# A written-out order for the first fifteen chunks of the Mixture, an early load of the first Mamba weights, and another opening

**Profile.** One profiled execution on the slowest core, in us unless ns is written; L12 is line 12 of the kernel. 1 busy time (PEld: TensorE's weight loads), 2 busy tenths in 40 slices (PEclk: granted clock), 3 DMA queues, 4 the chain that ended last, 5 costly groups with the idle time before them and its releaser, 6 DMA issues. The chain is left out here.

```text
span 667.4 us, 10186 instructions; the slowest of 8 cores (661.8 to 667.4 us)
## 1 busy us (share of the span) xinstructions
PE 610.9 (92%) x3321; PEld 391.9 (59%) x3321; DVE 510.3 (76%) x851; ACT 441.5 (66%) x1063; POOL 382.5 (57%) x351
## 2 busy tenths in 40 slices
PE   5899999899899989969999998998999889999997
PEld 3677788433334333447778865766675647765765
DVE  1887887659995999578878777878795557955875
ACT  4577777577636856266778864885695647954865
POOL 1579999239953798055999966433531125314413
PEclk9999999979999999999999999999999999999999
DMA  6940000300000000110000011300000000000000
GB/s 156 320 152 0 1 2 0 86 0 1 1 0 0 1 0 0 48 64 0 1 1 1 1 61 67 112 3 0 1 2 2 21 0 1 2 2 0 2 2 17
DMA packets 4307, 18.91 MB, mean 28 GB/s; under 512 B 1056, under 2 KB 1696, under 8 KB 2848
## 3 DMA queue, kind: packets, MB, share of 16 engines
q1 hardware_dynamic: 4256, 18.27, 8.6%
HBM read 18.01 MB, written 0.26 MB: 27 GB/s over the span
## 5 line engine op out<-in xcount | busy, mean ns | idle before, releaser
L591 POOL TENSOR_TENSOR hlm<-hm,hhm 128x512 fp32r<-128x512 f32 x90 | 123.7, 1375 | 1.7 <-ACT hhm L546 1.6
L539 ACT ACTIVATE sgm<-banks 128x512 f32<-128x512 f32 x92 | 54.9, 597 | 48.6 <-PE banks L464 48.4
L460 PE MATMUL banks<-xhm,wghm 128*128 128x512 f32 x184 | 74.7, 406 | 9.5 <-DVEq L314 6.3
L318 DVE TENSOR_TENSOR gum<-banks,sgm 128x512 f32<-128x512 f32 x88 | 60.5, 688 | 24.6 <-ACT sgm L539 24.3
L1060 POOL TENSOR_TENSOR dBu_mamba<-dtu_mamba,Bs_mamba 128x1024 f32<-128x1024 f32 x30 | 70.2, 2360 | 6.6 <-ACT Bs_mamba L897 3.3
L464 PE MATMUL banks<-xlm,wghm 128*128 128x512 f32 x184 | 73.6, 400 | 0.0
L461 PE MATMUL banks<-xhm,wglm 128*128 128x512 f32 x184 | 73.3, 398 | 0.0
L1104 DVE TENSOR_TENSOR_SCAN hs_mamba<-banks,dBu_mamba 128x1024 f32<-128x1024 f32 x32 | 72.2, 2278 | 0.2
L326 DVE TENSOR_TENSOR hm<-banks,gum 128x512 f32<-128x512 f32 x88 | 59.6, 681 | 8.1 <-POOL hlm L591 5.5
L802 PE MATMUL banks<-ffn_raw,ident 128*128 128x512 f32 x128 | 62.9, 617 | 1.0 <-DVE ffn_raw L1118 1.0
L546 ACT ACTIVATE hhm<-hm 128x512 fp32r<-128x512 f32 x92 | 57.5, 625 | 8.3 <-DVE hm L326 7.0
(11 more groups left out here) (267 smaller groups left out, 1496.7 us busy)
## 6 DMA issues: line engine op xcount, KB each, us to landing
expert_raw<-in_experts SPq DMA_DIRECT2D x7, 1152.0 KB, 15.7
ffn_raw<-in_ffn SPq DMA_DIRECT2D x2, 1813.0 KB, 7.2
rot<-in_consts SPq DMA_DIRECT2D x2, 1024.0 KB, 6.0
mamba_w<-in_mamba SPq DMA_DIRECT2D x2, 696.0 KB, 6.9
ffn_vec<-in_ffn SPq DMA_DIRECT2D x2, 262.5 KB, 23.6
expert_raw<-in_experts SPq DMA_DIRECT2D x2, 192.0 KB, 4.1
expert_raw<-in_experts SPq DMA_DIRECT2D x1, 384.0 KB, 6.1
cell_w<-in_cell SPq DMA_DIRECT2D x1, 321.5 KB, 2.9
```

Of the source, the lines that this page charges most:

```text
L318: dve.tensor_tensor(gu[:, q % EARLY, :], ps[:, 4 + q % 2, :], sg[:, q % 2, :], ALU.mult).then_inc(product.sem, 1)
L460: pe.matmul(ps[:, bank, :], lhsT=wgh[:, s, at:at + P], rhs=xh[:, :], start=True, stop=False)
L539: act.activation(sg[:, q % 2, :], ps[:, 2 + q % 2, :], ACT.Silu).then_inc(silu.sem, 1)
L591: pool.tensor_tensor(hl[:, j % RING, :], h[:, j % HRING, :], hh[:, j % RING, :].bitcast(F32), ALU.subtract).then_inc(low.sem, 1)
```

**Old kernel.**

- time, median of 3 runs: 668.32 us (668.12 to 670.14)
- profiled execution's own time: 669.18 us
- its span on the slowest core: 667.4 us (cores 661.8 to 667.4)
- granted TensorE clock, per core: 0.987 to 0.995
- PE busy (TensorE matmuls): 610.9 us, 92%
- PEld busy (TensorE weight loads): 391.9 us, 59%
- DVE busy (VectorE): 510.3 us, 76%
- ACT busy (ScalarE): 441.5 us, 66%
- POOL busy (GpSimd): 382.5 us, 57%
- DMA: 18.91 MB, mean 28 GB/s

**Reference program.**

```python
x = x + 0.5 * mixture(layernorm(x))        # phase m0
x = x + mamba(layernorm(x))                # phase n1, two layers
x = x + 0.5 * mixture(layernorm(x))        # phase m2, same weights
x = x + 0.5 * attention_ffn(layernorm(x))  # f3, two layers
x = x + cell(layernorm(x))                 # n4, c4
x = x + 0.5 * attention_ffn(layernorm(x))  # f5

def mixture(x):                            # x: 512 tokens x 128 on a core
    scores = sigmoid(x @ gate_w.T)         # 64 experts
    choice = scores + gate_bias            # 8 groups of 8 experts
    # group score: sum of its two highest; the 4 best groups stay
    # the 8 best experts of those; weights = scores / sum * 2.5
    rw = routing_weights(choice, scores)   # 512 x 64, zero where not chosen
    # every expert (width 88) is computed for every token and weighted
    routed = sum(rw[:, e] * ((silu(x @ Wg[e].T) * (x @ Wu[e].T)) @ Wd[e].T) for e in range(64))
    shared = (silu(x @ Sg.T) * (x @ Su.T)) @ Sd.T   # width 176
    return routed + shared
```

**Patch.**

- `FIRST_STEPS`: the first fifteen chunks of the Mixture are written out call by call on each engine, and the loop takes the rest. `hidden_high` and `hidden_low` are split, so that the parts of the down weights (`down_high`, `down_low`) stand as items of their own.
- In the loop two down products come in every third step, not in every second.
- `mamba_w0` is allocated ahead of the first Mixture and loaded behind its other loads; the second layer's weights are loaded in the norm, as before.
- The opening sends the identity on ScalarE's queue and X on SyncE's, sets the mean matrix with a memset, issues three groups of expert weights in the opening itself, loads the function table there, and runs seven products of zeros on TensorE.

```diff
 POOL_LOWS = EARLY + AHEAD
 LAG = 3
+FIRST_STEPS = 5
 HRING = 3
 
-EARLY_LOADS = 4
+OPENING_PRODUCTS = 7
+OPENING_LOADS, EARLY_LOADS = 3, 4
 FIRST_SPLIT = [26, 30, 34, 38]
...
-        n = 2 if (q - EARLY) % 2 and j + 1 < q else 1
+        n = 2 if (q - EARLY) % 3 == 2 and j + 1 < q else 1
         steps.append((q, list(range(j, j + n))))
         j += n
     return steps + [(None, [k]) for k in range(j, CHUNKS)]
...
         routed = [0]
-        steps = moe_schedule()
+        steps = moe_schedule()[FIRST_STEPS:]
 
         def set_of(j):
             return (j - SHARED) // SET_CHUNKS
...
                 tt(v[3], v[1], v[2], ALU.max)
+                gated(0)
...
                 tt(w[2], b[:, :, 0], b[:, :, 1], ALU.max)
+                gated(1)
...
                 tt(w[3], w[1], w[2], ALU.max)
...
                 tt(gsf, w[0], w[3], ALU.add)
-                gated(0)
...
+                gated(2)
...
-                gated(1)
+                gated(3)
...
                 then(dve.tensor_reduce(rank[:, :, :].rearrange("p t g -> p (t g)"),
...
-                gated(2)
+                gated(4)
...
-                gated(3)
+                gated(5)
...
                     then(dve.max(top[:, t, :], ta[:, t * E:(t + 1) * E]))
...
-                gated(4)
+                gated(6)
...
-                gated(5)
+                gated(7)
...
-                gated(6)
...
                 then(dve.tensor_reduce(tot[:, :], tat, AX_X, ALU.add))
...
+                gated(8)
...
                 then(dve.reciprocal(tot[:, :], tot[:, :]))
...
-                gated(7)
...
                 then(dve.tensor_copy(RW[:, :, 0:E], tat))
-                gated(8)
                 settle()
                 tt(RW[:, :, E:2 * E], tat, RW[:, :, 0:E].bitcast(F32), ALU.subtract)
+                gated(9)
+                gated(10)
                 dve.wait_ge(turned.sem, turned.at(1))
                 dve.tensor_copy(rT[:, :], ps[:, TURN, :]).then_inc(rcopied.sem, 1)
-                gated(9)
+                low_part(14)
+                weighted(2)
+                gated(11)
+                weighted(3)
+                gated(12)
+                weighted(4)
+                weighted(5)
+                weighted(6)
+                gated(13)
+                low_part(15)
+                low_part(16)
+                low_part(17)
+                weighted(7)
+                gated(14)
...
+                    else:
+                        pe.wait_ge(rcopied.sem, rcopied.at(1))
+                        pe.wait_ge(pr.spread_built, 1)
...
-                for q in range(EARLY):
-                    gates(q)
-                    if 0 <= q - 5 < SHARED:
-                        down_product(q - 5)
-
-                pe.wait_ge(scored.sem, scored.at(1))
-                pe.wait_ge(route.sem, route.at(routed[0]))
-                for t in range(NT):
-                    last = pe.transpose(ps[:, TURN, t * P:(t + 1) * P], RW[:, t, :].bitcast(F32), pr.ident[:, :])
-                last.then_inc(turned.sem, 1)
-
-                gates(EARLY)
-                pe.wait_ge(rcopied.sem, rcopied.at(1))
-                pe.wait_ge(pr.spread_built, 1)
-                for k in range(SETS - 1):
-                    spread(k)
...
+                routing_logits()
+                gates(0)
+                gates(1)
+                gates(2)
+                gates(3)
+                gates(4)
+                gates(5)
+                gates(6)
+                gates(7)
+                down_product(0)
+                gates(8)
+                gates(9)
+                gates(10)
+                down_product(1)
+                turn_weights()
+                gates(11)
+                spread(0)
+                gates(12)
+                spread(1)
+                gates(13)
+                down_product(2)
+                gates(14)
+                down_product(3)
+                spread(2)
+                down_product(4)
                 for q, js in steps:
-                    if q is not None and q > EARLY:
+                    if q is not None:
                         gates(q)
...
+                def down_high(j):
+                    if j >= RING:
+                        act.wait_ge(down.sem, down.at(j + 1 - RING))
+                    act.activation(wdh[:, j % RING, :], raw[:, j, 2 * P:3 * P], ACT.Copy).then_inc(wd_high.sem, 1)
+
                 def hidden_high(j):
...
                 act.activation(xh[:, :], XN[:, :], ACT.Copy).then_inc(parts.sem, 1)
                 high_part(0)
+                scores()
                 high_part(1)
+                silu_gate(0)
                 high_part(2)
-                act.wait_ge(logits.sem, logits.at(1))
-                act.activation(score[:, :, :].rearrange("p t e -> p (t e)"), ps[:, TURN, 0:NT * E],
-                               ACT.Sigmoid).then_inc(scored.sem, 1)
+                down_high(0)
+                silu_gate(1)
                 high_part(3)
-                for q in range(EARLY):
-                    silu_gate(q)
-                    high_part(q + AHEAD)
-                    if 0 <= q - 1 < SHARED:
-                        hidden_high(q - 1)
+                high_part(4)
+                high_part(5)
+                down_high(1)
+                silu_gate(2)
+                high_part(6)
+                hidden_high(0)
+                silu_gate(3)
+                down_high(2)
+                down_high(3)
+                silu_gate(4)
+                high_part(7)
+                silu_gate(5)
+                high_part(8)
+                down_high(4)
+                silu_gate(6)
+                hidden_high(1)
+                high_part(9)
+                silu_gate(7)
+                high_part(10)
+                high_part(11)
+                high_part(12)
+                silu_gate(8)
+                high_part(13)
+                high_part(14)
+                high_part(15)
+                down_high(5)
+                silu_gate(9)
+                silu_gate(10)
+                high_part(16)
+                down_high(6)
+                silu_gate(11)
+                hidden_high(2)
+                silu_gate(12)
+                hidden_high(3)
+                silu_gate(13)
+                hidden_high(4)
+                high_part(17)
+                hidden_high(5)
+                high_part(18)
+                down_high(7)
+                silu_gate(14)
+                hidden_high(6)
+                hidden_high(7)
                 for q, js in steps:
                     if q is not None:
                         silu_gate(q)
                     for j in js:
+                        down_high(j)
                         hidden_high(j)
                     if q is not None and q + AHEAD < CHUNKS:
                         high_part(q + AHEAD)
...
+                def down_low(j):
                     if j >= RING:
                         pool.wait_ge(down.sem, down.at(j + 1 - RING))
...
-                for q in range(POOL_LOWS):
-                    low_part(q)
-                    if 0 <= q - 5 < SHARED:
-                        hidden_low(q - 5)
+                low_part(0)
+                low_part(1)
+                low_part(2)
+                low_part(3)
+                down_low(0)
+                low_part(4)
+                low_part(5)
+                hidden_low(0)
+                low_part(6)
+                down_low(2)
+                low_part(7)
+                low_part(8)
+                down_low(3)
+                low_part(9)
+                low_part(10)
+                low_part(11)
+                low_part(12)
+                down_low(1)
+                hidden_low(1)
+                down_low(4)
+                down_low(5)
+                down_low(6)
+                low_part(13)
+                hidden_low(2)
+                hidden_low(3)
+                hidden_low(4)
+                hidden_low(5)
+                hidden_low(6)
+                down_low(7)
+                hidden_low(7)
                 for q, js in steps:
                     for j in js:
-                        hidden_low(j)
+                        down_low(j)
+                        if j < CHUNKS - 1:
+                            hidden_low(j)
...
                 sp.dma_start(pr.raw[:, lo:hi, :], experts[:, lo:hi, :]).then_inc(pr.loaded[g], 16)
 
         def load_first(sp):
-            sp.dma_start(*const(pr.tri, "tri")).then_inc(pr.gate_in, 16)
-            load_experts(sp, range(EARLY_LOADS))
+            load_experts(sp, range(OPENING_LOADS, EARLY_LOADS))
 
         def load_rest(sp):
 
@@ -2230,23 +2337,38 @@
             sp.dma_start(*const(pr.sel_hot, "sel")).then_inc(pr.late_in, 16)
             for layer in range(2):
                 sp.dma_start(pr.ffn_vec[:, layer, :], ffn[layer][:, FFN_CUT:]).then_inc(pr.vec_in, 16)
-
-        needed = [(pr.X[:, :], x), const(pr.ident, "ident"), const(pr.mean, "mean")]
```

(113 more changed lines are left out.)

4 lines of the change are left out of this document (1 added, 3 removed).

**Effect.** New time over old: 0.9844, so faster.

| | before | changed |
|---|---|---|
| time, median of 4 runs | 669.23 us (668.12 to 670.32) | 657.69 us (657.54 to 658.58) |
| span of the slowest core, profiled execution | 667.4 us (core 0) | 655.8 us (core 1) |
| spans of all cores | 661.8 to 667.4 us | 653.4 to 655.8 us |
| granted TensorE clock, by core | 0.987 to 0.995 | 0.997 to 1.000 |
| PE, DVE, ACT, POOL busy | 610.9, 510.3, 441.5, 382.5 us | 610.1, 518.1, 442.3, 381.7 us |

The ratio is 0.9844 (95% interval 0.9817 to 0.9871), so the kernel became faster by 10.4 us (1.56% of 669.23). The two medians of four lie 11.5 us apart; against the 668.2 us that before took in the median of 20 later executions it is 10.5. The medians are over all executions, and the ratios leave out the few in which one die ran slower at a lower clock.

What follows compares the result with a forecast made beforehand. Phases run one behind the other, so a phase ending sooner moves everything behind it; TensorE has the most work in the Mixture. Gains 2 + 5.4 + 1 = 8.4 us give 659.9 us; predicted 660 us, range 655 to 664.5.

Steps and rivals of the forecast that it cites:

- Mixture, forecast 5.4 us for both together: Both Mixture phases: first products sooner and sparser down products regain 1.5 us early and 1.2 us later, 2.7 us each.
- the 1.2 us of the forecast: Later gaps of each Mixture phase: two down products in every third step instead of every second regain 1.2 us.
- a full GpSimd: Mixture, 50 to 60 us: GpSimd is busy 10.00 us, TensorE stands at 9.34; sparser down products relieve it.
- Mamba, forecast 1.0 us: Start of Mamba: with weights there long before, the 2.21 us wait for them goes; 1.0 us gained.
- the 1.0 us assumed: Start of Mamba: some 1.0 us of the change of phase remains even with early weights.
- Opening, forecast 2 us: Kernel start: centering 0.8 us sooner, plus 1.2 us for matmuls sped by products ahead of the norm; 2 us.
- the 0.8 us assumed: Opening: without the mean matrix transfer and with the identity on a second queue, centering starts 0.8 us sooner.
- the 1.2 us counted for a higher clock: Opening: products ahead of the norm speed the norm's two pairs of centering matmuls and the first chunks, 1.2 us.
- The other side, 675 us: Mixtures: fixed ScalarE and GpSimd order makes TensorE wait on queued parts, some 5 us each, 675 us; slower had chance 0.06.

**Why the prediction was right.**

The prediction was 660 us with a range of 655 to 664.5; 657.7 us were measured. Each of its three places gave time, but the sizes for Mamba (too small) and for the opening (too large) were off in opposite directions, and most of the Mixture's gain in its first pass came with a clock that the prediction did not consider. That the sum of 8.4 us came near the measured 10.4 is in part luck.

**The main cause.** The kernel became faster by 10.4 us because TensorE waits less in three places and falls to half clock (a granted clock of 0.5, 1.2 of 2.4 GHz) less often. Each place was tried alone: the written order and schedule of the Mixture alone brought 4.0 us (664.1 against 668.2 us), the first Mamba weights loaded early alone 3.1 us (665.4), the new opening alone 2.9 us (665.0). That adds up to 10.0 of the 10.4 us; the intervals of the three together leave some 2 us either way. On the core that set the time in the profile the Mamba weights weighed most: 5.8 of 11.6 us.

**Mixture, forecast 5.4 us for both together.** Right in size within the changed kernel, where the mean stage, norm included, fell by 2.96 us in the first and 2.65 us in the second; alone the order and schedule brought 4.0 us. The mechanism is shown where the clock stayed up in both kernels, in the second Mixture of core 0 (116.3 us, now 113.4). The first products of gate and up had stood behind routing steps: TensorE waited 3.07 us for one of them, and 0.54 us at the same place now. The sparser down products were worth 1.0 us in the second Mixture (114.5 instead of 113.5 us with the old schedule put back from the sixteenth chunk on, cores at full clock), about the 1.2 us of the forecast. But the reason given for them, a full GpSimd, is not shown: where TensorE differed most GpSimd was as busy with either schedule.

What the forecast had not seen is the clock. With the old order all eight cores fell back to half clock between 11 and 22 us of the span, in each of the four profiles with that order; with the new order 9 of 32 did. And this decided most of the first Mixture's gain. With one such stretch of 3.4 us the stage took 117.6 to 118.0 us in before and 116.6 to 117.2 us in the changed kernel and the one with the old opening put back; without it the last two took 113.6 to 115.3 us. So at equal clock the new order is worth about 1 us there, and the other 2 us came with the clock staying up. Why it stayed up, and what the old order would take there at full clock, no run shows. In the second Mixture such a stretch costs the new order about 1.2 us (113.3 and 113.6 us without, 114.4 to 114.8 with it), and nearly nothing in the old order, where TensorE waited anyway (115.8 to 116.3 us with a short one, 116.3 without). There it went away on all cores only where the new order and the early weights came together with the new schedule; order and schedule without the early weights left it on six cores, order and early weights with the old schedule on five. What decides it is open.

**Mamba, forecast 1.0 us.** This is the step that failed: the late weights were priced as a wait alone. The wait itself was larger (the phase change takes 0.3 us behind the last piece of the norm, not the 1.0 us assumed, so the slowest core got back 1.6 us). And behind it TensorE fell to half clock on four cores, which cost them another 1.5 to 4.25 us. With the early load alone the stage took 150.05 us on all cores instead of 150.6 to 155.9. What brought the half clock was, as far as the runs show it, TensorE's idle time in the wait. In before and in the kernels with the Mixture alone and the opening alone together, the seven cores that were idle for 2.2 us or more fell, and the seventeen that were idle for 2.0 us or less did not. With six products of zeros put in the wait of before no core fell (151.3 to 151.8 us), but the weights also came early in that profile: on one core alone was the wait as long as on the cores that fell. The term was 2.8 us in the mean of the cores and 5.8 us on the slowest, not 1.0.

The Trainium skill's page "TensorE: Matmul & The Clock Gate", section "What's actually happening", says that "the default state is throttled, and activity releases the throttle". The traces agree: 2.2 to 2.9 us of idle time ahead of the half clock on the four cores of before that fell, and no half clock there on any core of the kernels with early weights, where each core was idle for 0.6 us. The same page, section "HAM oscillation — how this bites in real kernels", describes a kernel whose every wait for a transfer ends in throttled products. Here one wait did so, on four cores of eight.

**Opening, forecast 2 us.** Too much for the part it plays beside the others: the start came 1.2 us sooner in the mean, against the 0.8 us assumed, but the 1.2 us counted for a higher clock did not come on most cores. The centering products took 2.05 us on the slowest core before and after. Seven products ahead of them raised the clock in time on one core of eight in the changed kernel and on three of eight with the opening alone, and the slowest core sets the time. On the one core where they did, norm and first Mixture took 113.6 us, against 114.5 to 115.0 on the five others at full clock, so the 1.2 us are about right for a core that gets them. With the old opening put back the changed kernel took 659.0 us, 1.3 us more (0.7 by the ratios). That it brought 2.9 us when alone is in its profile mostly a Mamba stage without half clock (152.8 to 150.6 us in the mean); it then took part of what the early weights take too. That profile is of one of its fastest executions (663.3 us, median 665.0). That the three parts still add up, though this loss is counted twice in them, would fit with the second Mixture's half clock, which went away on all cores only in the combination, and is also within the intervals; it was not tried by itself.

**The other side, 675 us,** by parts queued behind a later item on ScalarE and GpSimd, did not come: TensorE's waits for low parts of weights in the second Mixture's first chunks are 0.98 and 0.54 us, and its waits for all low parts of that stage come to 2.7 us, against 3.2 in before (core 0).

**What to carry to other kernels.**

A wait for a transfer on TensorE is not priced by its length alone: look at the granted clock of each core in the 10 us behind it, on all cores, since the slowest sets the time. In a chain of small VectorE steps, put the product that TensorE waits for as soon as its inputs are there, not behind the chain's next result. Cores at full clock and cores that fell to half clock, compared within the same profile, tell an order's gain from the clock's.

**What the hardware showed that was not expected.**

The price of half clock depends on what the stage waits for. At the start of Mamba stretches of 3.4, 6.8 and 10.2 us at half clock cost 1.5, 2.6 and 4.25 us in before, and 2.6 and 4.2 us again for the two longer ones in the kernel with the Mixture's order alone. One stretch of 3.4 us cost about 2 us in the new order of the first Mixture, 1.2 us in the second, and about nothing in the old order of the second.

A third level of the granted clock appeared: 0.81, neither of the usual two. In the kernel with only the Mixture's new order and schedule all eight cores were at it from 33 to 37 us. In the kernel with the early weights alone two cores were; cores 5 and 6, 33 to 37 us:

```profile
core 5: us, PE busy (x) PEld busy (x) DVE busy (x) ACT busy (x) POOL busy (x), PEclk, DMA share, GB/s
33.00:37.00 4.00, 3.45 (x17) 2.32 (x16) 2.73 (x5) 2.52 (x6) 1.53 (x3) 1.00 0.98 319
core 6: us, PE busy (x) PEld busy (x) DVE busy (x) ACT busy (x) POOL busy (x), PEclk, DMA share, GB/s
33.00:37.00 4.00, 3.58 (x14) 2.41 (x14) 2.98 (x6) 2.46 (x6) 1.47 (x2) 0.81 1.00 335
```

The Trainium skill's page "TensorE: Matmul & The Clock Gate", section "Seeing it yourself", tells of a limiter that takes a whole die to 13/16 of the clock once three of its cores run dense matmuls. 13/16 is 0.81, which agrees; but here cores 6 and 7 were at it while cores 4 and 5 of the same die stood at 1.00, and the measurement decides. All four kernels that showed it ran on one chip. The profiles of before and of the changed kernel have no such stretch.
